# A cross-attention and quantised feed-forward block on one core: weight rounding, transfers, the first feed-forward chunk and the constant row are reordered

## What was changed

W2 is scaled, rounded and cast on VectorE, as W1 is, and its largest value is taken in quarters, later; ScalarE rounds no weights. The stores of the third and fourth chunk of q and k and the quarters of the weights become portions (`extras`) spread over the steps; the rows of maxima of the first two tiles are issued by SyncE and not by ScalarE. The first `norm2`, `ffn1` and `hidden` come amid the last tiles of attention, with three PSUM banks for `ffn1` in turn and not four. The constant row is made on all partitions, and GpSimd adds it to x (`add_constant`) ahead of `finish`, in place of the ninth matmul, its splitting and three small transfers.

```diff
     b1 = sb("b1", [P, FT])
-    b2 = sb("b2", [1, DIM])
...
     TABLE_BANKS = (0, 1, 2, 3)
-    PARTS2 = ((0, TILES - WT), (TILES - WT, TILES))
-    FACTORS2 = ((0, WT), (WT, TILES - WT), (TILES - WT, TILES))
+    PARTS2 = ((0, TILES // 2), (TILES // 2, TILES))
+    H_BANKS, Y_BANK = 3, 4
 
     v_out = ps[:, 6:8, :].rearrange("p b n -> p (b n)").rearrange("p (i h c) -> p i h c", i=WT, h=HEADS)
...
+            def extras(p):
+
+                if p == 1:
+                    store_keys(2, 0)
+                    store_keys(2, 1)
+                if p == 2:
+                    store_queries(2)
+                if 2 <= p < 6:
+                    load_weights(0, p - 2)
+                if p in (5, 6):
+                    store_keys(3, p - 5)
+                if p == 7:
+                    store_queries(3)
+                if 8 <= p < 12:
+                    load_weights(1, p - 8)
 
             def loads(it):
...
-                chunk = 2 * it
+                chunk, p = 2 * it, 4 * it
                 if it:
                     max_row(it, 0)
-                    load_v(it * 4, 0)
-                    if it == 1:
-                        load_weights((4, 5))
+                    load_v(p, 0)
                     if it < TAIL - 1:
-                        sp.wait_ge(s_ps, GROUPS * (4 * it + 2))
+                        sp.wait_ge(scr_ok[it + 1], STORES)
+                        sp.wait_ge(s_ps, GROUPS * (p + 2))
                         load_max_k(chunk + 2, 0)
+                    extras(p)
                     max_row(it, 1)
                     if it < TAIL - 1:
...
-                    load_weights((6, 7))
+                load_v(p + 2, 1)
                 if it < TAIL - 1:
-                    sp.wait_ge(s_ps, GROUPS * (4 * it + 4))
+                    sp.wait_ge(s_ps, GROUPS * (p + 4))
                     load_max_k(chunk + 3, 1)
+                extras(p + 2)
                 max_row(it, 3)
                 if it < TAIL - 1:
                     load_max_q(chunk + 3, 1)
                     load_main_k(chunk + 2, 0)
                     load_main_q(chunk + 2, 0)
-                if it == 0:
-                    load_weights((2, 3))
-                    for n in (2, 3):
-                        sp.wait_ge(scr_ok[n], STORES)
...
-            store_scratch(2)
+            max_row(0, 1)
             sp.wait_ge(prod_half, 4 * NWIDE)
+            extras(1)
             for it in range(TAIL):
                 loads(it)
 
-            sp.wait_ge(r2_ok, 3)
-            sp.wait_ge(r2_zero, 1)
-            for i in range(3):
-                sp.dma_start(r2rows[i:i + 1, :], r2p[0:1, i, :]).then_inc(r2_ld, 16)
             for n in range(NWIDE):
...
@@ -423,12 +431,7 @@
         def _(pool):
             pool.memset(mhalf[:, :], -0.5).then_inc(consts_ok, 1)
             pool.memset(neg128[:, :], -QOFF).then_inc(consts_ok, 1)
-            pool.memset(ones3[:, :].bitcast(f32), 0.0).then_inc(consts_ok, 1)
-            pool.memset(rnd[:, 0:1], ROUND).then_inc(consts_ok, 1)
-            pool.memset(rnd[:, 1:2], -ROUND).then_inc(consts_ok, 1)
             pool.memset(zero[:, :], 0.0).then_inc(zero_ok, 1)
-            pool.wait_ge(consts_ok, 5)
-            pool.memset(ones3[0:3, :], 1.0).then_inc(rows_ok, 1)
 
             def pads(b):
...
+            def add_constant(n):
+
+                pool.wait_ge(xqa_ok, n + 1)
+                for tl in range(n * WT, (n + 1) * WT):
+                    ins = nc.gpsimd.tensor_tensor(x_sb[:, tl, :], x_sb[:, tl, :], r2c, ALU.add)
+                ins.then_inc(xc_ok, 1)
+
+            for j in range(3):
+                low_part(*lagged(TAIL - 1, j, 2))
+                add_bias(*lagged(TAIL - 1, j, 2))
+            low_part(TAIL - 1, 1)
+            rstd2(0)
...
+            rstd2(0)
+            add_bias(TAIL - 1, 1)
             low_part(TAIL - 1, 2)
             add_bias(TAIL - 1, 2)
-            rstd2(0)
+            add_bias(TAIL - 1, 3)
             low_part(TAIL - 1, 3)
-            add_bias(TAIL - 1, 3)
+            pool.wait_ge(r2_ok, 1)
+            add_constant(0)
             rstd2(1)
-
-            for i in range(3):
-                pool.wait_ge(r2_read, i + 1)
-                nc.gpsimd.tensor_copy(r2p[:, i, :], r2[:, :]).then_inc(r2_ok, 1)
-                pool.wait_ge(r2_ok, i + 1)
-                if i < 2:
-                    nc.gpsimd.tensor_tensor(r2[:, :], r2[:, :], r2p[:, i, :], ALU.subtract).then_inc(r2_read, 1)
-            rstd2(2)
+            for n in range(1, NWIDE):
+                add_constant(n)
 
 
...
-            def weight_round(step):
-
-                i = step % 4
-                if step < 4:
-                    act.wait_ge(isw_ok[1], 1)
-                    part = w2f[:, i * WIDE:(i + 1) * WIDE]
-                    nc.scalar.activation(part, part, ACT.Identity, scale=ISW[:, 1:2], bias=rnd[:, 0:1]).then_inc(wr_ok, 1)
-                else:
-                    act.wait_ge(wr_ok, i + 1)
-                    nc.scalar.activation(w2q.rearrange("p k n -> p (k n)")[:, i * WIDE:(i + 1) * WIDE],
-                                         w2f[:, i * WIDE:(i + 1) * WIDE], ACT.Identity, bias=rnd[:, 1:2]
-                                         ).then_inc(w2u_ok, 1)
-
             def exps(it, ph, gs):
 
                 p = 4 * it + ph
...
                 if o:
                     oT_copy(*o)
-                if it == 2 and j > 1:
-                    weight_round(j - 2)
-                if it == 3:
-                    for i in ((2,), (3,), (4, 5), (6, 7))[j]:
-                        weight_round(i)
 
             for it in range(TAIL):
...
 
+                if n == 1:
+                    act.wait_ge(wu_ok[1], 2)
                 for f in range(FT):
                     act.wait_ge(h_ps, FT * n + f + 1)
                     if f == 0 and n > 1:
                         act.wait_ge(y_ps, 2 * (n - 1))
-                    nc.scalar.activation(hq[n % 2][:, f, :], ps[:, 1 + f % 4, :], ACT.Identity, scale=UA[:, 0:1],
-                                         bias=b1u[:, f:f + 1]).then_inc(h_sb, 1)
+                    nc.scalar.activation(hq[n % 2][:, f, :], ps[:, 1 + (FT * n + f) % H_BANKS, :], ACT.Identity,
+                                         scale=UA[:, 0:1], bias=b1u[:, f:f + 1]).then_inc(h_sb, 1)
+                    if n == 0 and f == 4:
+                        oT_copy(TAIL - 1, 3)
                     if f == 5 and n + 1 < NWIDE:
                         xqT_copy(n + 1)
 
+            def last_exponents():
+
+                for g in range(GROUPS):
+                    exps(TAIL - 1, 3, (g,))
+                    high_probs(TAIL - 1, 3, (g,))
+                    if g == 1:
+                        xqT_copy(0)
+                oT_copy(TAIL - 1, 2)
+
             step(TAIL, 0)
-            step(TAIL, 1)
-            xqT_copy(0)
-            step(TAIL, 2)
+            last_exponents()
...
-            def biases():
-
-                dve.wait_ge(ld_misc, LD_MISC)
-                V.reciprocal(IS12, s12[:, :])
-                link(V.tensor_tensor(C12, s12[:, :], SW, ALU.mult))
-                link(V.reciprocal(IC12, C12))
-                V.tensor_tensor(UA[:, 0:1], C12[:, 0:1], IS12[:, 1:2], ALU.mult)
-
-                V.tensor_scalar(b1i[:, :], b1[:, :], IC12[:, 0:1], -I32, ALU.mult, ALU.max)
...
+            def scales(i):
+
+                link(V.tensor_tensor(C12[:, i:i + 1], s12[:, i:i + 1], SW[:, i:i + 1], ALU.mult))
+                ins = V.reciprocal(IC12[:, i:i + 1], C12[:, i:i + 1])
+                if i == 0:
+                    ins = V.tensor_tensor(UA[:, 0:1], C12[:, 0:1], IS12[:, 1:2], ALU.mult)
...
+            def second_bias():
+
+                scales(1)
+                link(V.tensor_scalar(b2i, b2[:, :], IC12[:, 1:2], -I32, ALU.mult, ALU.max))
+                link(V.tensor_scalar(b2i, b2i, I32, ROUND, ALU.min, ALU.add))
+                link(V.tensor_scalar(b2i, b2i, ROUND, None, ALU.subtract))
+
+            def weight_scaled(i, half):
 
                 cols = slice(half * 2 * WIDE, (half + 1) * 2 * WIDE)
-                if second:
-                    dve.wait_ge(w1r_ok, half + 1)
-                    V.tensor_scalar(w1q.rearrange("p k n -> p (k n)")[:, cols], w1f[:, cols], ROUND, ROUND,
-                                    ALU.add, ALU.subtract).then_inc(w1u_ok, 1)
-                else:
-                    dve.wait_ge(isw_ok[0], 1)
-                    V.tensor_scalar(w1f[:, cols], w1f[:, cols], ISW[:, 0:1], SMAX, ALU.mult, ALU.min).then_inc(w1r_ok, 1)
-
-            def weight_clip():
-                dve.wait_ge(w2u_ok, 4)
-                q = w2q.rearrange("p k n -> p (k n)")
-                V.tensor_scalar(q, q, SMIN, SMAX, ALU.max, ALU.min).then_inc(wq_ok, 1)
+                raw = (w1f, w2f)[i][:, cols]
+                dve.wait_ge(isw_ok[i], 1)
+                V.tensor_scalar(raw, raw, ISW[:, i:i + 1], SMAX, ALU.mult, ALU.min).then_inc(ws_ok[i], 1)
+
+            def weight_rounded(i, half):
+
```

(209 more changed lines are left out.)

143 lines of the change are left out of this document (56 added, 87 removed).

## What the kernel has to compute

```python
x = x + xattn(layernorm(x), ctx, pos)     # q, k with axial rotation; softmax over 64 keys; @ Wout + bout
# feed-forward on x_n = layernorm(x):
x_q  = clip(round(x_n / s1), -8, 7) * s1
sw1  = max(abs(W1)) / 7;  W1_q = clip(round(W1 / sw1), -8, 7) * sw1;  b1_q = round(b1 / (s1*sw1)) * s1*sw1
h    = x_q @ W1_q.T + b1_q                # 256 -> 1024
h_q  = clip(round(relu(h) / s2), 0, 15) * s2
sw2  = max(abs(W2)) / 7;  W2_q, b2_q likewise
x    = x + h_q @ W2_q.T + b2_q            # 1024 -> 256
```

## Baseline

| | |
|---|---|
| time, median of 3 runs (lowest, highest) | 229.26 us (229.22, 229.69) |
| the profiled execution's own time, and its span | 230.73 us, 228.8 us |
| busy PE / VectorE / ScalarE / GpSimd | 179.8 / 162.8 / 151.0 / 138.7 us |
| 55 to 80, 80 to 95, 95 to 110 us: DMA share | 1.09, 0.90, 0.97 |
| the same: granted TensorE clock | 0.66, 0.75, 0.50 |
| 110 to 125, 125 to 140, 140 to 155 us: DMA share | 0.62, 0.65, 0.52 |
| 185 to 200, 200 to 229 us: PE busy | 12.95 of 15, 24.24 of 29 |

### Profiler output for the unedited kernel

The page is one execution under the profiler, slowest core; times in us unless marked ns, Lnnn a source line. Parts: engine busy times, 40 slices in busy tenths (PEclk is TensorE's granted clock), DMA queues, the critical chain, the costliest instruction groups (busy, mean ns, idle before and its releaser), DMA issues.

```text
span 228.8 us, 5571 instructions
## 1 busy us (share of the span) xinstructions
PE 179.8 (79%) x2094; PEld 121.6 (53%) x2098; DVE 162.8 (71%) x342; ACT 151.0 (66%) x255; POOL 138.7 (61%) x133
## 2 busy tenths in 40 slices
PE   0586999992558759699998893899877559799983
PEld 0252466451256646567766662576655355467663
DVE  2767589889735746665898889679795878848342
ACT  5778556841268846657588498279997817887850
POOL 1299899998519876447488779248898971100000
PEclk9996799999555985755599799569999959999998
DMA  6999985799999969998367773902820000011213
GB/s 145 319 334 215 245 235 159 144 194 294 181 155 294 322 186 191 271 167 161 107 176 155 171 115 100 182 11 50 187 54 6 1 3 0 0 49 57 80 65 121
DMA packets 32497, 33.77 MB, mean 148 GB/s; under 512 B 6494, under 2 KB 29047, under 8 KB 32247
## 3 DMA queue, kind: packets, MB, share of 16 engines
q1 hardware_dynamic: 32050, 33.18, 62.7%
q10 hardware_dynamic: 420, 0.24, 0.5%
HBM read 18.86 MB, written 8.39 MB: 119 GB/s over the span
## 4 chain that ended last, share of the span: by engine, by line
PE 26%; POOL 20%; issue 18%; DVE 15%; ACT 15%; DMA 3%; ACTq 1%; POOLq 0%
POOL proj_or_probs L497 7%; POOL prod_or_out L497 6%; PE ps L1269 5%; POOL rot_or_w L456 4%; PE ps L1183 4%; PE ps L1160 3%; DVE prod_or_out L832 3%; DMA qk<-mrow 3%; ACT trig_or_ffn L693 3%; PE ps L1064 3%; PE ps L1257 2%; PE ps L1137 2%; ACT ctx_or_p L635 2%; DVE nmax L862 2%; DVE trig_or_ffn L966 2%
## 5 line engine op out<-in xcount | busy, mean ns | idle before, releaser
L635 ACT ACTIVATE ctx_or_p<-ps 128x512 f32<-128x512 f32 x64 | 37.4, 585 | 29.8 <-PE ps L1137 29.7
L862 DVE TENSOR_REDUCE nmax<-ps 128x8 f32<-128x512 f32 x64 | 42.7, 687 | 18.5 <-PE ps L1084 17.6
L497 POOL TENSOR_TENSOR proj_or_probs<-ctx_or_p,proj_or_probs 128x512 f16<-128x512 f32 x32 | 37.2, 1176 | 23.6 <-ACT proj_or_probs L647 23.4
L497 POOL TENSOR_TENSOR prod_or_out<-ctx_or_p,prod_or_out 128x512 f16<-128x512 f32 x32 | 36.8, 1160 | 12.7 <-ACT prod_or_out L647 12.6
L1084 PE MATMUL ps<-qk,q_st 96*64 96x192 f16 (+2 forms) x416 | 32.5, 281 | 11.4 <-DVE nmax L862 11.4
L1137 PE MATMUL ps<-qk,k_st 97*64 97x192 f16 (+2 forms) x416 | 31.2, 273 | 8.6 <-issue 4.7
L1084 PEld LDWEIGHTS ps<-qk,q_st 96*64 96x64 f16 x416 | 20.4, 135 | 20.0 <-DVE nmax L862 10.7
L1137 PEld LDWEIGHTS ps<-qk,k_st 97*64 97x64 f16 x416 | 18.2, 128 | 15.1 <-issue 13.0
L456 POOL TENSOR_TENSOR rot_or_w<-prod_or_out 128x512 f32<-128x512 f32 x16 | 23.0, 1454 | 2.8 <-DVE prod_or_out L832 2.2
L1183 PE MATMUL ps<-wo,o_buf 128*128 128x256 f32 x64 | 23.2, 496 | 0.0
L832 DVE TENSOR_TENSOR prod_or_out<-ps,trig_or_ffn 128x512 f32<-128x512 f32 x32 | 20.0, 682 | 3.8 <-PE ps L1064 2.4
(11 more groups left out here) (131 smaller groups left out, 329.8 us busy)
## 6 DMA issues: line engine op xcount, KB each, us to landing
k_scr<-hl_or_h SPq DMA_DIRECT2D x12, 256.0 KB, 4.3
k_st<-k_scr SPq DMA_DIRECT2D x16, 176.0 KB, 3.6
qk<-q_scr SPq DMA_DIRECT2D x32, 88.0 KB, 4.5
xln_or_v<-v_all SPq DMA_DIRECT2D x16, 144.0 KB, 3.5
trig_or_ffn<-in_w SPq DMA_DIRECT2D x8, 256.0 KB, 4.4
out_y<-prod_or_out SPq DMA_DIRECT2D x8, 256.0 KB, 2.2
x_sb<-in_x SPq DMA_DIRECT2D x1, 1536.0 KB, 9.4
qk<-qk SPq DMA_DIRECT2D x1, 1536.0 KB, 14.2
```

Of the source, the lines that this page charges most:

```text
L497: nc.gpsimd.tensor_tensor(p_lo[ph % 2][:, cols], p32[:, g, :], p_hi[ph % 2][:, cols], ALU.subtract).then_inc(plo_ok, 1)
L635: nc.scalar.activation(p32[:, g, :], ps[:, 2 + g % 2, :], ACT.Exp, scale=SM_SCALE).then_inc(exp_ok, 1)
L862: V.tensor_reduce(nmax[:, ph % 2, HG * g:HG * g + HG], ps[:, g % 2, :].rearrange("p (h k) -> p h k", k=SEQ), AX.X, ALU.max, negate=True).t ...
```

## Timing with the edit

Change in run time: +3.4%.

The changed kernel takes 237.11 us (median of four runs, 235.72 to 241.1); the kernel before, beside it, 229.24 us. The ratio is 1.034, with a 95% interval of 1.024 to 1.043: slower, where 215 us was forecast. The profiled execution took 235.72 us, with a span of 233.9 us. Executions of one kernel differ by some microseconds, and each trace is of a single one: that of the kernel before took 230.73 us, 1.5 us over its median, and that of the changed kernel was the fastest of its four.

What follows compares the result with a forecast made beforehand. Bounds: crowded DMA engines from 55 to 110 us, and an almost serial chain at the end before steady feed-forward. The terms 5 + 1.5 + 7 + 1.8 - 1 gave some 14 us: 215 us, 8 times in 10 between 207.5 and 222.

Steps and rivals of the forecast that it cites:

- The transfers: Crowded attention steps, 55 to 110 us: stores and half of W2 move to later steps with room, 5 us in all.
- The rival that the prediction named: VectorE's in-order work holds up first product and transposes, later stores only shift crowding to steps 5-8: 232 us; slower 0.06.
- The biases: End chain: ScalarE loses its rounding of W2 and VectorE's biases are split, about 1.5 us.
- the first normalisation now needs eight tiles, not twelve: Last tiles, third term: earlier normalisation, first eviction after the last exponents; ScalarE could be through by 183 us.
- the start of the second product from a sum of VectorE's busy times: Third term: VectorE's queue, 20 us or more from about 169 us, starts the second product near 190 us, 7 us earlier.
- the three banks in place of four: First product of the feed-forward: three banks instead of four may give back about 1 us.
- The ninth matmul: Feed-forward's end: sixteen closing matmuls of 0.11 us go, 1.8 us; idle GpSimd adds the row beside them.

## Review

### Why the prediction was wrong

**The main cause.** The change gains a few microseconds in the middle and loses some 11 at the end, and the loss lies in one part of it: the first feed-forward chunk set amid the last tiles, with the variance that it needs set into a full attention step. With that order alone put back, and the transfers, W2 on VectorE, three PSUM banks and GpSimd's addition left as changed, the kernel took 224.96 us, 0.985 (0.975 to 0.995) of the kernel before; with the whole change it takes 237.11 us, 1.034 (1.024 to 1.043). The difference of the ratios is 4.9%, 11 us. Two pieces of the order were also undone alone: with the variance of those eight tiles left out altogether the kernel took 230.68 us, 1.001 of the kernel before beside it, and with the factors of the second normalisation made in three parts and not in halves 233.4 us, 1.013. Together that is more than the 11 us, so these are not exact shares.

**The transfers: the mechanism was right; more came at the spot than forecast, and less at the end.** 5 us were forecast from stores and weights moved out of the crowded steps. In the trace the changed kernel is 9.1 us ahead when step 7's maxima are done (steps are counted from 0), but step 8 then takes 10.8 us, against 7.0, with the DMA engines full again (share 1.07 from 101 to 112 us), and 5.4 us are left. The rival that the prediction named, that the later stores only shift the crowding, holds for this one step. The stores alone, put on the kernel before, brought 4.85 us at step 7 and a ratio of 0.989 (0.979 to 1.000). With everything but the new order, so with the other gains too, it was 1.5%, some 3.5 us of time. So more than half of the lead at step 7 does not arrive even then.

**The biases: mis-sized.** 1.5 us were forecast for ScalarE without W2 and for VectorE's biases split over steps. The kernel before works the biases out in one go, and TensorE waits 4.60 us for the maxima behind them; that step, step 12, takes 12.1 us, and 7.2 us with the biases split. These 4.9 us show in the trace of the kernel before what a burst on VectorE costs in a full step, and the change sets another burst into step 14.

**The step that failed: "the first normalisation now needs eight tiles, not twelve", counted as a gain.** The diff says where the variance of these eight tiles runs: in step 14, among the maxima. It was taken as less work and not asked what it stands beside. There its seven operations on eight columns take 4.1 us, since three of them last until GpSimd's running operation ends (1.07 to 1.13 us; 0.17 with GpSimd idle). TensorE waits 4.31 us for the maxima behind them and then needs 2.01 us for a projection of 1.07. Step 15 closes 11.7 us after step 14. Without these operations it closes after 6.0 us, and the kernel took 230.68 us, level with 230.49 us for the kernel before beside it. Spread over three steps they gave nothing back (238.85 us): VectorE sets the pace of all three. The kernel before does the same work, for twelve tiles, after the last maxima: there it takes 3.2 us beside GpSimd too, but no maxima wait behind it.

**The second step that failed: the start of the second product from a sum of VectorE's busy times.** The prediction added 20 us of work to the start of VectorE's queue, about 169 us, and had the product begin 7 us earlier, near 190 us. It began at 199.2 us, 1.6 us later than before. Two readings behind it were off: the exponents at 171.0 us are tile 14's, and tile 15's begin at 177.25 us; and of the two normalisations taken at over 4 us each, the second takes 1.38 us in both kernels. But the sum is not what failed. A sum of busy times leaves out that each queue runs in order: from tile 13's residual to the first second product VectorE is busy for 11.7 of 16.3 us. TensorE's transposes for the feed-forward wait for a normalisation of 4.3 us, and tile 15's last two groups of logits stand behind them, so its last exponent begins at 183.9 us, against 180.7. Its output projection stands behind the second chunk's transposes, for which TensorE waits 2.90 us, until the constant row is done, so the last residual comes at 197.5 us, 3.9 us later than before, though tile 13's was 2.6 us ahead. And since the factors are made in halves, the third chunk's normalisation waits for this last residual and runs beside GpSimd's additions: its four pieces take 2.56 us, where they took 1.38. Its transposes begin at 207.27 us, against 202.44. From tile 13's residual to the end it is 51.0 us, against 43.3 in the kernel before and 43.6 with the old order put back.

**How the 7.7 us divide.** In the profiled executions 4.2 us lie ahead of the first second product (16.3 us, against 12.1) and 3.4 us behind it (34.7, against 31.2). Behind it most is the factors in halves: with three parts, and the order else as changed, this stretch took 31.8 us. Ahead of it the share of each link is open: moving the first transposes behind tile 15's logits alone gave nothing (238.77 us), since its weighted sum then still stood behind the first products.

**The rival of the prediction was near, with the wrong culprit in part.** 232 us was named for VectorE holding up the first product and the transposes with W2, the constant row and the normalisations. The constant row does hold up the transposes, but by its place in the new order: with the order put back and the same work on VectorE, the last stretch takes 43.6 us. The work is not free there. The chain of waits then runs on VectorE alone for 21 us up to the first second product, as the prediction had it, and that product begins 13.7 us after tile 13's residual, against 12.1 in the kernel before. Whether W2, the constant row or the three banks in place of four, for which 1 us was taken off, cost these 1.6 us was not tested.

**The ninth matmul:** 1.8 us were forecast. With the old order, from the first second product to VectorE's last operation it is 26.5 us without it (197.44 to 223.96), against 27.8 us (197.59 to 225.44) in the kernel before: 1.3 us.

### What to carry to other kernels

Work that starts earlier has to be paid for where it now stands: read which engine sets the pace there, and what stands behind the new instruction in each in-order queue, before counting the earlier start as a gain. A sum of one engine's busy times is a lower bound for a stretch and no forecast of it, where four engines hand over to each other. Tiny operations on VectorE belong where GpSimd is idle or where nothing waits behind them, and a load that is moved later needs its first reader moved too: with the spread transfers alone put on the kernel before, quarters of the weights that came a step after their reductions cost 4.1, 5.0 and 3.4 us of waiting, and the kernel took 241.98 us.

### What the runs showed of the hardware

VectorE operations on 128x8 floats took 0.16 to 0.17 us with GpSimd idle, and up to 1.13 us beside GpSimd's subtractions of 128x512, ending within 0.03 us of GpSimd's own end. The Trainium skill, page "SBUF — State Buffer", section "SBUF: two separate sides", says that VectorE, when its operation has two inputs in SBUF or runs in a two-port mode, and GpSimd share a pair of ports as an exclusive lock, which the one that starts first holds for a whole instruction while the other blocks; the trace agrees, in that the ends of the small operations follow GpSimd's, and not their own size.

After long waits TensorE's work ran at about half its speed. In the changed kernel, after 4.31 us of waiting in step 15, the granted clock was 0.50 (1.2 GHz) from 159.7 to 166.5 us, and the four matmuls of the output projection took 2.08 us in place of 1.13; in the kernel before the wait of 4.60 us for the biases was followed by 2.08 us too. There a wait of VectorE's making is paid twice. A slow projection alone does not show a long wait: in the kernel without the variance one of 2.08 us followed a wait of 1.50 us, and in the changed kernel three steps with waits of 1.50 to 1.51 us kept their 1.13 us. In the profiled execution with the old order the same drop came in steps 14 and 15 without the variance there; single executions can differ by that much.
